# Masked attention with a sign-weight feed-forward: q projected four batches ahead, batch 0 copied straight into its stack, bulk loads on GpSimd's queue

**Profiler page.** How to read it: one execution, slowest core, us unless ns; L and a number is a source line. 1 busy time by engine, 2 the same in 40 slices (tenths; PEclk the granted TensorE clock), 3 DMA queues, 4 the chain that set the end, 5 groups by cost and what they waited for, 6 DMA issues and landing times.

```text
span 233.8 us, 5527 instructions
## 1 busy us (share of the span) xinstructions
PE 196.9 (84%) x1734; PEld 148.3 (63%) x1734; DVE 168.7 (72%) x354; ACT 137.9 (59%) x311; POOL 71.8 (31%) x86
## 2 busy tenths in 40 slices
PE   0621898957699999999799979997999799999884
PEld 0500254634478877887588758875887588777774
DVE  7721865886637798779877987798779977843572
ACT  2200155946559478946794679476856785688050
POOL 4240001000344047405540474036412741245050
PEclk9999999988979999999999999999999999999999
DMA  5669564698715254526252535254525452010011
GB/s 140 208 170 219 133 185 125 192 301 250 188 39 140 79 140 126 142 80 181 79 137 79 147 114 137 79 137 123 137 79 137 123 137 79 1 48 0 3 45 46
DMA packets 28500, 28.66 MB, mean 123 GB/s; under 512 B 3410, under 2 KB 24582, under 8 KB 28486
## 3 DMA queue, kind: packets, MB, share of 16 engines
q1 hardware_dynamic: 27926, 26.66, 43.1%
q0 software_dynamic: 560, 1.84, 2.2%
HBM read 18.44 MB, written 9.91 MB: 121 GB/s over the span
## 4 chain that ended last, share of the span: by engine, by line
PE 59%; DVE 16%; DMA 10%; SPq 6%; issue 4%; ACT 4%; ACTq 0%; DVEq 0%
PE ps_ctx L450 12%; PE ps_down L476 11%; PE ps_exp L431 10%; PE ps_max L419 9%; DMA stack<-parts_dram 5%; DVE maxima L703 5%; PE ps_up L466 4%; PE ps_down L466 3%; DVE q_parts L695 3%; PE ps_up L399 2%; PE ps_turn L408 2%; SPq L203 2%; PE ps_turn L458 2%; DMA down_raw<-in_down_t 2%; DMA parts_dram<-q_parts 2%
## 5 line engine op out<-in xcount | busy, mean ns | idle before, releaser
L703 DVE TENSOR_REDUCE maxima<-ps_max 128x2 f32<-128x512 f32 x128 | 85.8, 682 | 37.0 <-PE ps_max L419 35.7
L613 ACT ACTIVATE probs<-ps_exp 128x512 f32<-128x512 f32 x128 | 75.6, 600 | 35.8 <-PE ps_exp L431 32.7
L419 PE MATMUL ps_max<-stack 97*128 97x256 bf16 x256 | 52.7, 290 | 11.5 <-DMA stack<-parts_dram 8.0
L431 PE MATMUL ps_exp<-stack 99*128 99x256 bf16 x256 | 52.0, 286 | 7.0 <-DMA stack<-neg_max_rows 4.4
L353 POOL TENSOR_TENSOR hid_lo<-hidden,hid_hi 128x512 fp32r<-128x512 f32 x29 | 37.0, 1277 | 37.3 <-ACT hid_hi L628 36.9
L419 PEld LDWEIGHTS ps_max<-stack 97*128 97x128 bf16 x256 | 25.0, 103 | 20.6 <-issue 9.8
L450 PE MATMUL ps_ctx<-probs,v_ones 128*32 128x256 f32 x512 | 36.6, 405 | 0.0
L431 PEld LDWEIGHTS ps_exp<-stack 99*128 99x128 bf16 x256 | 17.7, 100 | 24.0 <-issue 16.8
L476 PE MATMUL ps_down<-down_sign,hid_hi 128*128 128x256 f32 x112 | 30.9, 307 | 0.0
L476 PE MATMUL ps_down<-down_sign,hid_lo 128*128 128x256 f32 x112 | 28.1, 282 | 0.0
L360 POOL TENSOR_TENSOR out_all<-out_all,x_all (+1 forms) x7 | 8.9, 1271 | 59.1 <-DVE out_all L753 59.1
(11 more groups left out here) (70 smaller groups left out, 292.9 us busy)
## 6 DMA issues: line engine op xcount, KB each, us to landing
stack<-parts_dram SPq DMA_DIRECT2D x16, 384.0 KB
stack<-parts_dram SPq DMA_DIRECT2D x48, 128.0 KB
parts_dram<-q_parts SPq DMA_DIRECT2D x17, 192.0 KB, 2.1
parts_dram<-q_parts SPq DMA_DIRECT2D x17, 128.0 KB, 1.9
parts_dram<-q_parts SPq DMA_DIRECT2D x34, 64.0 KB, 1.8
out<-out_all POOLq DMA_DIRECT2D x7, 256.0 KB, 2.6
up_raw<-in_up_t SPq DMA_DIRECT2D x2, 512.0 KB, 3.4
down_raw<-in_down_t SPq DMA_DIRECT2D x2, 512.0 KB, 4.0
```

The lines of the kernel that those rows point to most:

```text
L419: mm = nc.tensor.matmul(ps_max[h % 2][:, t * T:(t + 1) * T], stack[r][0:K_MASKED, QUERY, h, t * P:(t + 1) * P], stack[r][0:K_MASKED, KEY, ...
L431: mm = nc.tensor.matmul(ps_exp[h % 2][:, t * T:(t + 1) * T], stack[r][0:K_ALL, KEY, h, t * P:(t + 1) * P], stack[r][0:K_ALL, QUERY, h, :], ...
L613: nc.scalar.activation(probs[:, h, :], ps_exp[h % 2][:, :], ACT.Exp, scale=SCALE).then_inc(exp_done, 1)
L703: nc.vector.reduce_max(maxima[:, h // HALF, h % HALF, :], ps_max[h % 2][:, :].rearrange("p (t k) -> p t k", t=TT), AX_X).then_inc(maxed, 1)
```

**Old kernel.**

| what | value |
|---|---|
| runs | 232.95 us median |
| profiled execution, its own time | 235.46 us |
| its span | 233.8 us |
| TensorE matmul busy | 196.9 us (84%) |
| VectorE busy | 168.7 us (72%) |
| ScalarE busy | 137.9 us (59%) |
| TensorE busy in 0 to 22 us | 5.42 of 22 |
| in 22 to 40 us | 15.92 of 18 |
| in 40 to 58 us | 13.40 of 18 |
| in 58 to 72 us | 11.86 of 14 |
| in 128 to 156 us | 26.70 of 28 |

**Reference program.**

```python
# x: (16, 128, 256) = (batch, D, T); mask: (16, 256) of zeros and ones; NH = 8 heads, dk = 16
q = transpose(x) @ Wq.T                               # one projection serves as q, k and v
scores = einsum('bhqd,bhkd->bhqk', qh, qh) / sqrt(dk)
logits = (scores * cmask + (1 - cmask) * -1e30) * rmask
ctx = einsum('bhqk,bhkd->bhqd', softmax(logits), qh)
a = ctx @ Wo.T
hidden = relu((a @ sign(up).T) * up_scale)            # hidden size 1024
return x + (hidden @ sign(down).T) * down_scale * output_scale
```

**Patch.**

- q of batch b + 4, not b + 3, is projected, split and stored in slot b; four q's instead of three are projected before slot 0.
- Batch 0 doesn't go through DRAM: twelve copies of its three parts, six issued by the sync engine and six by ScalarE, and two mask rows go straight into stack 0, and the first score waits for these fourteen.
- The first x, masks and projection weights are loaded in single pieces, those of x 0 and 1 by the sync engine, the others by ScalarE; VectorE masks x 0. The constant rows of stacks 2 and 3 and the ones beside v are set elsewhere.
- The loads of the feed-forward weights, of x from 4 on and of the masks from 4 on are issued by GpSimd, each piece after a certain load of maxima has landed. The sign conversions of the weights move to heads 6 and 7 of slot 0, heads 0, 1, 5, 6, 7 of slot 1 and head 0 of slot 2.

```diff
+SIGNS = [(0, 6), (0, 7), (1, 0), (1, 1), (1, 5), (1, 6), (1, 7), (2, 0)]
+FIRST_COPIES = 14
...
+        def copy_part(queue, n, side, block):
+            queue.dma_start(stack[0][block * DK:(block + 1) * DK, side, :, :],
+                            q_parts[0][:, n, :]).then_inc(first_copied, 16)
...
             def first():                                          # sync
...
+                for side, rows in ((KEY, neg16), (QUERY, r16)):
+                    row = rows[0:1, :].rearrange("p (a t) -> p a t", a=1).broadcast_to([1, NH, T])
+                    sp.dma_start(stack[0][EDGE:K_MASKED, side, :, :], row).then_inc(first_copied, 16)
+                sp.wait_ge(q_mid_done, 1)
+                for side, block in ((KEY, 0), (QUERY, 0), (KEY, 1), (QUERY, 2)):
+                    copy_part(sp, MID, side, block)
+                sp.wait_ge(q_lo_done, 1)
+                for side, block in ((KEY, 5), (QUERY, 4)):
+                    copy_part(sp, LO, side, block)
                 for row, rows in ((R_ROW, r16), (NEG_ROW, neg16)):
                     sp.dma_start(edges[:, row, :], rows[:, :]).then_inc(mask_stored, 16)
-                sp.wait_ge(mask_stored, 2 * 16)
-                load_mask(2, 6, x_second)
-                sp.wait_ge(constants_set, RING)
-                store_parts(0, 0)
-                store_parts(1, 1)
-                for r in range(RING - 1):
-                    load_edge(r, r)
-                sp.wait_ge(parts_stored[0], 64)
-                load_stack(0, 0)
+                store_parts(1, 1)
+                sp.wait_ge(mask_stored, 2 * 16)
+                sp.wait_ge(constants_set, RING)
+                load_edge(1, 1)
                 sp.wait_ge(parts_stored[1], 64)
-                load_stack(1, 1)
-                store_parts(2, 0)
+                load_keys(1, 1)
+                load_queries(sp, 1, 1)
+                load_edge(2, 2)
                 load_maxima(0, 0, 0)
-                sp.wait_ge(parts_stored[0], 128)
-                load_stack(2, 2)
+                store_parts(2, 0)
             def slot(s, steps, before, ffn, ahead1, ahead):       # sync
...
                 if 0 in steps:
                     load_maxima(b, r, 1)
-                if isinstance(b, int) and b < 2:
-                    load_weights(b, 0)
+                    if isinstance(b, int) and b == 0:
+                        sp.wait_ge(parts_stored[0], 64)
+                        load_keys(2, 2)
+                        load_queries(sp, 2, 2)
+                        store_parts(3, 1)
                 if NH - 1 in steps:
...
-                        b3, r3, _ = s.batch(3)
-                        store_parts(b3, r3 % 2)
+                        b4, r4, _ = s.batch(4)
+                        store_parts(b4, r4 % 2)
             def slot(s, steps, before, ffn, ahead1, ahead):       # GpSimd
...
+                if isinstance(b, int) and b == 0:
+                    pool.wait_ge(max_loaded[0], 16)
+                    load_up(0)
...
+                    pool.wait_ge(max_loaded[1], 16)
+                    load_up(1)
                 if NH - 1 in steps and ahead:
+                    if not isinstance(b, int) and s.j == 1:
+                        pool.wait_ge(x_rest, 3 * 16)
...
+                    if isinstance(b, int) and b == 0:
+                        pool.wait_ge(max_loaded[0], 2 * 16)
+                        load_down(0)
+                        pool.wait_ge(max_loaded[1], 2 * 16)
+                        load_down(1)
+                    if isinstance(b, int) and b == 1:
+                        pool.wait_ge(max_loaded[0], 3 * 16)
+                        load_x(8, 12, x_rest)
+                        pool.wait_ge(max_loaded[1], 3 * 16)
+                        load_mask(8, B, x_rest)
+                        pool.wait_ge(max_loaded[0], RING * 16)
+                        load_x(12, B, x_rest)
             def first():                                          # ScalarE
+                act.dma_start(mask_first[:, 0, :], mask[0:1, :].partition_broadcast(P)).then_inc(x_first, 16)
+                act.dma_start(wq_d[:, :], wq_by_dim).then_inc(wq_d_loaded, 16)
...
                 q_high(0, 0, None, ps_up)
+                act.wait_ge(q_hi_done, 1)
+                for side, block in ((KEY, 2), (KEY, 3), (KEY, 4), (QUERY, 1), (QUERY, 3), (QUERY, 5)):
+                    copy_part(act, HI, side, block)
                 q_high(1, 1, None, ps_down)
                 values(0, 0)
                 values(1, 1)
-                q_high(2, 0, 1, ps_up)
+                act.wait_ge(first_copied, FIRST_COPIES * 16)
+                q_high(2, 0, None, ps_up)
+                act.wait_ge(parts_stored[1], 64)
+                q_high(3, 1, None, ps_down)
                 copy_maxima(0, 0)
             def first():                                          # VectorE
...
                 for h in range(NH):
                     maximum(0, h)
                     if h % HALF == HALF - 1:
                         for part in range(2):
                             split_maxima(0, h // HALF, part)
+                        split_projection(2 + h // HALF, h // HALF, bank=(ps_up, ps_down)[h // HALF])
```

More of the change, by code:

```diff
@@ L73, in attention_ffn @@
     edges = nc.dram_tensor("edges_dram", (B + 2, 2, T), BF16, kind="Internal").ap()
-    parts = nc.dram_tensor("parts_dram", (B + 1, STORED * DK, NH * T), BF16, kind="Internal").ap()
+    parts = nc.dram_tensor("parts_dram", (B + 2, STORED * DK, NH * T), BF16, kind="Internal").ap()
     ctx = ExitStack()
@@ L173, in attention_ffn, with part_rows, part_repeated, load_queries @@
         on_gpsimd = (1,)
+        def part_rows(b, at, times):
+            return parts[b, at * DK:(at + times) * DK, :].rearrange("(s d) (h t) -> (d h) s t", s=times, h=NH)
+        def part_repeated(i, n, times):
+            return q_parts[i][:, n:n + 1, :].broadcast_to([P, times, T])
+        def copy_part(queue, n, side, block):
+            queue.dma_start(stack[0][block * DK:(block + 1) * DK, side, :, :],
+                            q_parts[0][:, n, :]).then_inc(first_copied, 16)
+        def load_queries(queue, b, r):
+            for at, row in ((0, AT_HI - 1), (2 * DK, AT_HI - 1), (4 * DK, AT_LO)):
+                queue.dma_start(stack[r][at:at + 2 * DK, QUERY, :, :],
+                                parts[b, row * DK:(row + 2) * DK, :]).then_inc(stack_loaded[r], 16)
         def pipeline(engine, first, slot, last):
@@ L198, in store_parts, with store_part @@
             def store_parts(b, i):
[L200 to L203, removed]
+                def store_part(b, i, n, at, times):
+                    sp.dma_start(part_rows(b, at, times), part_repeated(i, n, times)).then_inc(parts_stored[i], 16)
                 sp.wait_ge(q_hi_done, b + 1)
                 sp.wait_ge(q_mid_done, b + 1)
-                store(MID, AT_MID, 2)
-                store(HI, AT_HI, 3)
-                store(HI, AT_LAST_HI, 1)
+                store_part(b, i, MID, AT_MID, 2)
+                store_part(b, i, HI, AT_HI, 3)
+                store_part(b, i, HI, AT_LAST_HI, 1)
                 sp.wait_ge(q_lo_done, b + 1)
-                store(LO, AT_LO, 1)
+                store_part(b, i, LO, AT_LO, 1)
             def load_edge(b, r):
@@ L217, in load_edge, with load_keys @@
                 sp.dma_start(stack[r][EDGE:K_MASKED, :, :, :], row).then_inc(stack_loaded[r], 16)
[L219 to L225, removed]
+            def load_keys(b, r):
+                sp.dma_start(stack[r][0:EDGE, KEY, :, :], parts[b, 0:EDGE, :]).then_inc(stack_loaded[r], 16)
             def load_maxima(b, r, half):
@@ L279, in slot @@
                         load_edge(b2, r2)
-                        sp.wait_ge(parts_stored[r2 % 2], s.of_parity(2) * 64 + 64)
-                        load_stack(b2, r2)
+                        sp.wait_ge(parts_stored[r2 % 2], s.of_parity(2) * 64 + r2 % 2 * 64)
+                        load_keys(b2, r2)
+                        load_queries(sp, b2, r2)
                     if ahead1:
@@ L284, in slot @@
                         load_maxima(b1, r1, 0)
-                    if isinstance(b, int) and b < 2:
-                        load_weights(b, 1)
                     if ahead:
-                        b3, r3, _ = s.batch(3)
-                        store_parts(b3, r3 % 2)
[L290 to L307, removed]
+                        b4, r4, _ = s.batch(4)
+                        store_parts(b4, r4 % 2)
             def last():
@@ L330, in first @@
             def first():
-                nc.gpsimd.memset(x_all[:, B:B + 2, :], 0.0)
-                nc.gpsimd.memset(mask_all[:, B:B + 2, :], 0.0)
+                nc.gpsimd.memset(x_all[:, B:B + 3, :], 0.0)
+                nc.gpsimd.memset(mask_all[:, B:B + 3, :], 0.0)
+                for v in v_ones:
+                    nc.gpsimd.memset(v[:, :, :, DK:2 * DK], 1.0)
                 nc.gpsimd.memset(ident[:, :], 0.0).then_inc(ident_zeroed, 1)
```

(96 more changed lines are left out.)

45 lines of the change are left out of this document (22 added, 23 removed).

**After the run.** The edit cost 1.2% of the run time.

The changed kernel takes 236.96 us (median of 20 runs, 234.98 to 239.68) where the one before takes 233.78 us in the same series: a ratio of 1.0124 (95% interval 1.0093 to 1.0155), 1.2% slower. Ratios and intervals here compare the executions in the fast state alone, so they differ a little from the ratio of the medians. Profiled executions stand beside these medians: before 233.8 us of span and 235.46 us of own time, after 236.8 and 238.44 us. Differences read from two traces are those of two single executions, and these two were 1.7 and 1.5 us slower than their medians.

What follows compares the result with a forecast made beforehand. The prediction took TensorE as the limit from about 64 us and waiting before it as what could be won: 7 + 4.5 - 2 = 9.5 us, giving 223.5 us, with a range of 218.5 to 228.5 us.

Steps and rivals of the forecast that it cites:

- 7 us kept from the front: Before slot 0: first score 8.6 us earlier by direct copies of batch 0, less 1.5 us, so 7 us kept.
- 4.5 us for a wait at slot 3: Fourth score stage, waiting to 64.33 us through a 6.79 us stack landing: q parts a batch earlier end it, 4.5 us allowed.
- 2 us for two waits of the sign conversions: End of slots 0 and 1: ScalarE waits in order for weight pieces released by landed maxima; 2 us charged.
- forecast near 13.3 us: First score: six sync-engine copies, 3.2 us from about 8 us, plus a 2.1 us landing; 8.6 us earlier than 21.87 us.
- the loss here, 1.5 us: After the first score: VectorE's two splits between first maxima and batch 1's later stack load take 1.5 us off.
- The part carried over unchanged: From about 64 us: TensorE is the limit, 26.70 us busy of 28 from 128 to 156; nothing it does there gets less.
- The strongest way to the other side: Both sign waits stop ScalarE 4 us or more, batch 1's late stack eats the rest; about 235 us; slower: chance 0.03.

**Why the prediction was wrong.**

The forecast was 223.5 us, faster; measured were 236.96 us, slower by 1.2%. The sum behind it was 7 us kept from the front, plus 4.5 us for a wait at slot 3, less 2 us for two waits of the sign conversions.

**The main cause.** The bulk loads on GpSimd's queue and the sign conversions that wait for them cost 6.4 us: with them alone put back (loads on the sync queue, conversions where they had been) the kernel took 230.59 us instead of 236.96 us, and was 1.4% faster than before the change (four runs, interval 0.7% to 2.1%). The rest of the change, copies of batch 0 and projection four ahead, is thus a gain of about 3 us, turned into a loss by its third part. Two kinds of wait stand behind the 6.4 us, and only the first has a price of its own:

- ScalarE met the down conversions in slot 1 before the weights were there. It stood 3.57 us, TensorE 4.36 us. Putting the conversions back alone gave 233.76 us, 3.2 us less. The prediction charged 2 us for both sign waits together; this term was of the right kind and too small: 3.2 us for the conversions alone.
- The 4 KB loads of negated row maxima, which every half slot of exponentials waits for, became slow. The first, with x and masks moving on GpSimd's queue, took 4.3 us from issue to use instead of 1.9 us. The second, with 512 KB of up weights and four small loads issued on that queue from 1.7 us before it, took 6.1 us instead of 2.5 us. Together that is 6.0 us, and it ate all but 0.2 us of the 6.2 us by which the first of them was issued earlier. The prediction had no term for it, and this is the step that failed: it reckoned with landed maxima releasing the bulk loads, and with ScalarE waiting for those, but not with what a released load does to the next maxima.

What the second wait cost is less clear. With the conversions back as well, releasing the up weights later brought the second landing to 2.2 us, and the first up piece on ScalarE's queue, with the small loads behind the maxima, brought it to 2.4 us. The kernel gained only 1.5 and 1.0 us by this, within the noise, since the next maxima then took 6.3 and 4.8 us. Conversions and loads put back together were 3.2 us faster than the conversions alone, and no run divides these 3.2 us further. With pieces of 32 KB, which shortens both kinds of wait, the landing took 2.6 us and the kernel 232.88 us.

Whether GpSimd's queue matters, beyond the moment at which the bytes are moved, stays open. The Trainium skill, page "DMA: Bandwidth & Descriptors", section "Queues, rings and completion order", says that every DMA engine serves its queues in turn and that a completion is posted only after all earlier writes of that engine, whatever their queue. Five places in the traces fit that rule, with 512 KB issued 1.8 to 4.5 us before the maxima. The maxima were there when the piece had landed or up to 0.9 us later: in the run with the first up piece on ScalarE's queue at 29.29 us (that piece landed at 28.4 us) and 41.77 us (a piece on GpSimd's queue, 41.8 us), in the changed kernel, all on GpSimd's queue, at 38.47 us (38.0 us), 44.77 us (44.5 us) and 51.84 us (51.8 us). By it the wait would be as long as the piece takes to land, here 3.3 to 6.8 us after its issue, on either queue. The 6.1 us are the exception, as their piece had landed 3.9 us before. From 31 to 33 us the sync queue took nearly all of the DMA engines' time (a share of 102%, GpSimd's queue 3.5%), so most of what moved was the stack of batch 2, issued right behind the maxima. But the stack was issued there too where they landed in 2.2 and 2.4 us, and the last of the small loads on GpSimd's queue landed at 34.0 us. What held these maxima up from 29 us on isn't shown. No run put the small loads on GpSimd's queue behind the maxima and left the rest alone.

**The 7 us kept from the front.** The first score was forecast near 13.3 us and came at 15.59 us, 6.3 us earlier than before instead of 8.6: the sync engine's six copies took 4.05 us to issue instead of 3.2 and were out by 11.74 us, and from there it was some 3.8 us to their use instead of 2.1, with the DMA engines of that stretch full (share 1.07 and 1.22 from 9 to 15 us). From the first score to the first exponential's matmul the way took 8.8 us instead of 6.3 before. The prediction put the loss here, 1.5 us, on the splits of q between the maxima and on batch 1's stack. But the first maxima were issued 4.6 us after the first score against 4.5 us before; the landing, 4.3 us instead of 1.9, made up the rest. So 3.8 us arrived at slot 0 (25.1 against 28.9 us), and at its head 4 they were gone (33.6 against 33.8 us). With bulk loads and conversions put back 6.5 us arrived at slot 0, near the 7 us forecast, and 3.2 us were left of them at slot 2.

**The 4.5 us for the wait at slot 3.** The chain of waits in the profile before showed 6.79 us of stack landing before 64.33 us, and the prediction took most of it for idle time. The timeline of before shows what TensorE really waited for there:

```profile
63.62 0.39 PE L431 MATMUL ps_exp<-stack 99*128 99x256 bf16 x2 [1.78 <-DMA stack<-neg_max_rows]
...
64.33 0.39 PE L419 MATMUL ps_max<-stack 97*128 97x256 bf16 x2 [0.32 <-DMA stack<-parts_dram]
```

It had waited 1.78 us for maxima and only 0.32 us for the stack; the rest of the landing lay under work. The reason given for the 4.5 us was thus wrong, yet time was won at this place. From the start of slot 2 to head 4 of slot 3 the kernel before took 22.2 us (50.7 to 72.9), the changed one 18.5 us, and the one with bulk loads and conversions put back 19.5 us (47.5 to 67.0). Before the change TensorE was fully busy from 65 to 68 us, behind those two waits, at a granted clock of 0.50; in the other two traces the clock was 1.00 there (from 58 to 73 us and from 54 to 67 us). So 2.7 to 3.7 us came in, and that this is near 4.5 us is in part luck. These are single executions, and no run parts the wait from the clock. The earlier projection also costs: with 32 KB weight pieces the maxima at slot 1 still took 4.2 us, issued behind a stack load and a q store that the new order had put close ahead of them.

**The part carried over unchanged.** TensorE's busy time from 128 to 156 us is 26.70 us in both. But level at head 4 of slot 3 (72.9 us in both traces), the changed kernel was 3.0 us behind at slot 6. Four operations of GpSimd, delayed by its wait for the last x, ran in a row for 5.17 us beside VectorE, whose small operations then took 1.15 us instead of 0.17. Loading x by one transfer removed this from the trace, where slots 4 and 6 then began 1.8 and 1.7 us earlier, and left the median at 236.56 us, so it isn't shown to cost anything in the end.

The strongest way to the other side that the prediction named, both sign waits and a late stack for about 235 us, was half right: the down wait was real, the up wait and the stack were not, and the maxima took their place.

**What to carry to other kernels.**

Find the smallest transfer that gates every stage, here 4 KB, and write down what else is issued within a few microseconds on either side of it; moving the bulk to another engine's queue doesn't take it out of the way. In this kernel the move, with its new releases and conversions, made it worse. Where an engine in program order converts what a released load brings, release and use must be more than a landing apart (here the second down piece was issued at 45.01 us and used at 51.82 us). A long transfer in the chain of waits isn't idle time. Read how long the engine that waits for it stands, and at which clock it runs afterwards, before a number goes into a sum.

**What the runs showed of the hardware.**

- A 4 KB load on the sync queue took 6.1 us with 512 KB issued on GpSimd's queue 1.7 us before it and four small loads behind those. It took 2.1 us with 512 KB issued on that queue 2.2 us before it and nothing small behind, 2.4 us with 512 KB issued on ScalarE's queue 1.8 us before it, and 6.2 us on the sync queue behind 512 KB of weights and a stack of 768 KB on that same queue. Each is a single placement in one trace.
- VectorE's operations of 8 elements went from 0.17 to 1.15 us while GpSimd's 1.28 us subtractions ran. The Trainium skill, page "GPSIMD Engine Reference", section "8. Key points", says that the two engines share their interfaces to the SBUF, with contention where VectorE has two SBUF inputs or runs in a 2-port mode. The trace agrees for the operation with two SBUF inputs (1.15 us at 72.64 us). An operation with one, at 71.41 us, took 1.15 us too; whether it ran in such a mode no trace shows.
- TensorE stood 4.36 us up to 53.08 us, with little work from 48 us on, and its granted clock was 0.50 of full speed, the 1.2 GHz level, from 51 to 57 us. Before the change it was 0.52 from 51 to 54 us, behind a wait of 2.61 us, and 0.50 from 65 to 68 us, behind waits of 1.78 and 0.32 us.
